# Ten TensorE products of constants taken out of six places behind the first scores

### What does this kernel compute?

```python
def _L0_ffn_ref(x, w_gate, w_up, w_down):
    gate = fp4_linear(x, w_gate)      # both operands quantised in blocks of 16
    y = fp4_linear(x, w_up)
    h = jax.nn.silu(gate) * y         # 512 x 352
    return fp4_linear(h, w_down)
...
# attention: 16 heads of 8, 4 groups of keys, causal softmax over 512 keys
scores = jnp.einsum('bhqd,bhkd->bhqk', q, k) * scale
...
x = x + 0.5 * _L0_ffn_ref(_layernorm(x, axis=-1), L0_ffn_w_gate, L0_ffn_w_up, L0_ffn_w_down)
x = x + _L0_attn_ref(_layernorm(x, axis=-1), L0_attn_w_qkv, L0_attn_w_o)
x = x + 0.5 * _L0_ffn_ref(_layernorm(x, axis=-1), L0_ffn_w_gate, L0_ffn_w_up, L0_ffn_w_down)
```

### What does the change do?

The six calls of `keep_clock` behind the first two scores are gone, with the wait that two of them carried. Nothing else moves.

```diff
-            transpose_k(1, s_v.done(2)); transpose_q(1); keep_clock(2, 6, s_kTe.done(1)); score(2, s_exp.done(0))
-            score(3); score(4, s_exp.done(1)); weigh(0, s_v.done(3)); transpose_k(2, s_exp.done(2)); transpose_q(2)
-            score(5, s_exp.done(3)); keep_clock(2, 2, s_kTe.done(2)); score(6, s_exp.done(4)); score(7)
-            weigh(1, s_pve.done(0)); score(8, s_exp.done(5)); score(9, s_exp.done(6)); weigh(2)
...
+            transpose_k(1, s_v.done(2)); transpose_q(1); score(2, s_exp.done(0)); score(3); score(4, s_exp.done(1))
+            weigh(0, s_v.done(3)); transpose_k(2, s_exp.done(2)); transpose_q(2); score(5, s_exp.done(3))
+            score(6, s_exp.done(4)); score(7); weigh(1, s_pve.done(0)); score(8, s_exp.done(5))
...
-            up(6, s_hcode.done(4)); centre_x1(3); keep_clock(2, 0); centre_attended(3); transpose_h(4)
-            residual(4, s_hid.done(6)); attended(0); keep_clock(1, 0); down(4); keep_clock(2, 0); transpose_x(7)
-            keep_clock(1, 0); gate(7); up(7); gate(8); up(8); gate(9, s_hcode.done(6)); up(9); transpose_h(5)
...
+            up(6, s_hcode.done(4)); centre_x1(3); centre_attended(3); transpose_h(4); residual(4, s_hid.done(6))
+            attended(0); down(4); transpose_x(7); gate(7); up(7); gate(8); up(8); gate(9, s_hcode.done(6)); up(9)
```

More of the change, by code:

```diff
@@ L997, in _ @@
             project(3); hide_keys(0); hide_keys(1, s_qTe.done(0), s_kTe.done(0)); score(0); score(1)
-            transpose_k(1, s_v.done(2)); transpose_q(1); keep_clock(2, 6, s_kTe.done(1)); score(2, s_exp.done(0))
-            score(3); score(4, s_exp.done(1)); weigh(0, s_v.done(3)); transpose_k(2, s_exp.done(2)); transpose_q(2)
-            score(5, s_exp.done(3)); keep_clock(2, 2, s_kTe.done(2)); score(6, s_exp.done(4)); score(7)
-            weigh(1, s_pve.done(0)); score(8, s_exp.done(5)); score(9, s_exp.done(6)); weigh(2)
-            centre_x1(0, s_exp.done(7)); centre_x1(1); score(10, s_exp.done(8))
+            transpose_k(1, s_v.done(2)); transpose_q(1); score(2, s_exp.done(0)); score(3); score(4, s_exp.done(1))
+            weigh(0, s_v.done(3)); transpose_k(2, s_exp.done(2)); transpose_q(2); score(5, s_exp.done(3))
+            score(6, s_exp.done(4)); score(7); weigh(1, s_pve.done(0)); score(8, s_exp.done(5))
+            score(9, s_exp.done(6)); weigh(2); centre_x1(0, s_exp.done(7)); centre_x1(1); score(10, s_exp.done(8))
             score(11, s_kn.done(3), s_pve.done(1)); weigh(3, s_exp.done(9)); centre_attended(0); centre_attended(1)
@@ L1009, in _ @@
             score(19, s_hid.done(5)); weigh(7); transpose_x(6, s_exp.done(17)); weigh(8); weigh(9); gate(6)
-            up(6, s_hcode.done(4)); centre_x1(3); keep_clock(2, 0); centre_attended(3); transpose_h(4)
-            residual(4, s_hid.done(6)); attended(0); keep_clock(1, 0); down(4); keep_clock(2, 0); transpose_x(7)
-            keep_clock(1, 0); gate(7); up(7); gate(8); up(8); gate(9, s_hcode.done(6)); up(9); transpose_h(5)
-            transpose_h(6, s_hid.done(8)); residual(5, s_silu.done(9)); attended(1); down(5); residual(6)
-            attended(2); down(6); transpose_h(7); transpose_h(8); transpose_h(9); residual(7); attended(3); down(7)
-            down(8); down(9)
+            up(6, s_hcode.done(4)); centre_x1(3); centre_attended(3); transpose_h(4); residual(4, s_hid.done(6))
+            attended(0); down(4); transpose_x(7); gate(7); up(7); gate(8); up(8); gate(9, s_hcode.done(6)); up(9)
+            transpose_h(5); transpose_h(6, s_hid.done(8)); residual(5, s_silu.done(9)); attended(1); down(5)
+            residual(6); attended(2); down(6); transpose_h(7); transpose_h(8); transpose_h(9); residual(7)
+            attended(3); down(7); down(8); down(9)
 _WEIGHTS = ["L0_attn_w_qkv", "L0_attn_w_o", "L0_ffn_w_gate", "L0_ffn_w_up", "L0_ffn_w_down"]
```

### What did one profiled run look like?

How to read it: one execution, slowest core, us unless ns; L and a number is a source line. 1 busy time by engine, 2 the same in 40 slices (tenths; PEclk the granted TensorE clock), 3 DMA queues, 4 the chain that set the end, 5 groups by cost and what they waited for, 6 DMA issues and landing times.

```text
span 69.6 us, 1409 instructions; the slowest of 8 cores (69.1 to 69.6 us)
## 1 busy us (share of the span) xinstructions
PE 62.6 (90%) x387; PEld 39.9 (57%) x387; DVE 57.3 (82%) x233; ACT 52.3 (75%) x127; POOL 39.2 (56%) x84
## 2 busy tenths in 40 slices
PE   0999987999999899999998999989999998899960
PEld 0989673544768688655352426347322377789850
DVE  0167999999999999999899698677988898989940
ACT  2458658865668998999999998899999597547300
POOL 5712889887765939833494902737920653484200
PEclk9999999999999999999999999999999999999999
DMA  0877100000000000000000000000000000010111
GB/s 0 218 123 212 29 10 0 0 0 5 0 14 5 0 0 0 0 0 0 0 0 0 5 0 0 9 0 0 0 0 0 0 0 9 0 38 0 36 39 38
DMA packets 2535, 1.38 MB, mean 20 GB/s; under 512 B 352, under 2 KB 2528, under 8 KB 2528
## 3 DMA queue, kind: packets, MB, share of 16 engines
q1 hardware_dynamic: 2384, 1.23, 6.8%
q10 hardware_dynamic: 144, 0.07, 0.5%
HBM read 1.03 MB, written 0.26 MB: 19 GB/s over the span
## 4 chain that ended last, share of the span: by engine, by line
PE 48%; DVE 21%; issue 10%; POOL 8%; ACT 5%; DMA 4%; DVEq 0%; POOLq 0%
PE psum L984 14%; PE psum L972 7%; PE psum L880 5%; PE psum L889 5%; PE psum L926 4%; DMA wraw<-in_L_ffn_w_gate 4%; POOL wa L336 4%; DVE psum L578 3%; PE psum L866 2%; PE psum L898 2%; PE psum L872 2%; POOL rstd L349 2%; POOL xq L342 2%; DVE qp L740 1%; PE psum L946 1%
## 5 line engine op out<-in xcount | busy, mean ns | idle before, releaser
L538 ACT ACTIVATE probs<-psum 128x1024 f32<-128x1024 f32 x20 | 19.2, 1026 | 0.3 <-PE psum L972 0.2
L827 PE MATMUL psum<-ident 128*128 128x128 f32 x52 | 10.6, 332 | 1.9 <-POOL ident L322 1.9
L984 PE MATMUL psum<-probs,v_sb 128*32 128x512 f32 x80 | 10.4, 603 | 0.2 <-issue 0.2
L827 PEld LDWEIGHTS psum<-ident 128*128 128x128 f32 x52 | 9.1, 242 | 2.5 <-POOL ident L322 1.9
L407 POOL TENSOR_SCALAR_AFFINE_SELECT probs<-probs 128x1024 f32<-128x1024 f32 x6 | 6.6, 1127 | 4.7 <-DVE kp L745 2.1
L336 POOL TENSOR_TENSOR ha<-h,hinv 128x352 f32<-128x352 f32 (+1 forms) x8 | 5.5, 691 | 3.6 <-DVE hinv L588 3.4
L880 PE MATMUL psum<-wT,xT 128*128 128x352 f32 (+2 forms) x20 | 7.0, 430 | 0.3
L349 POOL TENSOR_TENSOR rstd<-vareps,half 128x1 f32<-128x1 f32 x8 | 4.3, 550 | 4.7 <-ACT square L485 4.7
L889 PE MATMUL psum<-wT,xT 128*128 128x352 f32 (+2 forms) x20 | 6.7, 415 | 0.0
L972 PE MATMUL psum<-qT,kT 32*128 32x512 f32 x40 | 6.2, 493 | 0.1
L342 POOL TENSOR_TENSOR hq<-ht,hscale 128x352 f32<-128x352 f32 (+1 forms) x6 | 4.3, 722 | 3.1 <-DVE ht L604 3.1
(11 more groups left out here) (132 smaller groups left out, 159.0 us busy)
## 6 DMA issues: line engine op xcount, KB each, us to landing
out<-x_out SPq DMA_DIRECT2D x4, 64.0 KB, 1.6
wraw<-in_L_ffn_w_gate SPq DMA_DIRECT2D x1, 192.0 KB, 2.8
wraw<-in_L_ffn_w_up SPq DMA_DIRECT2D x1, 192.0 KB, 4.7
x<-x_in SPq DMA_DIRECT2D x3, 64.0 KB, 4.0
wraw<-in_L_ffn_w_down SPq DMA_DIRECT2D x1, 176.0 KB, 3.9
wqkv_sb<-in_L_attn_w_qkv SPq DMA_DIRECT2D x1, 96.0 KB, 3.7
x<-x_in ACTq DMA_DIRECT2D x1, 64.0 KB, 2.3
wo_sb<-in_L_attn_w_o SPq DMA_DIRECT2D x4, 16.0 KB
```

The costliest lines, as they stand in the source:

```text
L538: act.activation(probs[:, at:at + PAIR * J * P], psum[:, first:first + PAIR * 512], ACT.Exp, scale=ATT_SCALE).then_inc(s_exp.of(n), 1)
L827: pe.matmul(bank(place, P), ident[:, :], ident[:, :], start=True, stop=True)
L984: ins = pe.matmul(bank(PV_BANK[t])[g * ROWS:(g + 1) * ROWS, :], cols(v_sb, kt * G + g, ROWS), group_probs(m, g), start=m == FIRST_STEP[t], ...
```

### What were the times without the change?

| what | before |
|---|---|
| time, median of 3 (range) | 71.34 us (71.32 to 71.48) |
| the profiled execution's own time | 71.39 us |
| its span, slowest core (all cores) | 69.6 us (69.1 to 69.6) |
| busy: TensorE, VectorE, ScalarE, GpSimd | 90%, 82%, 75%, 56% |
| granted TensorE clock, mean of each core | 0.996 to 1.000 |
| the chain that ended last, by engine | TensorE 48%, VectorE 21%, no wait seen 10%, GpSimd 8%, ScalarE 5%, DMA 4% |
| products of constants (L827), all | 52 passes (two for each product), median 275 ns |
| those of the second place in the chain | 4 passes from 35.58 us, 0.64 us |
| TensorE busy, 56.0 to 60.6 us | 4.06 of 4.60 us |
| TensorE busy, 60.6 to 69.6 us | 6.58 of 9.00 us |

### What did the forecast say?

The prediction took waits for other engines' results, not the products, to bound the kernel: 0 us from eight products, at most 0.18 us at the second place. 71.34 less 0.0 to 0.2 gave 71.3 us, range 71.1 to 73.2.

### Faster or slower?

Run time went up by 1.8%.

The kernel after the change takes 72.67 us (four executions, 72.65 to 72.74) against 71.34 us (four executions as well, 71.32 to 71.48) before: ratio 1.018, 95% interval 1.0163 to 1.0196. It is 1.33 us slower.

What follows compares the result with a forecast made beforehand.

Steps and rivals of the forecast that it cites:

- The products cost nothing in five of the six places: First and last four places: waits for qT, oT, hT, xq and xT outlast the products; 0 us from eight products.
- two of the idle times that the prediction took from its rows: Last four places: TensorE stood idle 0.18 to 0.33 us each time although the products had been issued.
- At the second place 0.64 us of products stand on the chain of waits: Second place, the only one on the chain: without its products score(6) starts some 0.2 to 0.3 us sooner.
- the weighing behind it stays where it is: weigh(1) waits for VectorE's transpose of the weighed values, so it stays; at most 0.18 us of idle time given back.
- The clock holds without the products: TensorE's granted clock, at least 0.996 on every core before, keeps its level; the likeliest time stays 71.3 us.
- only with a quarter of the weight does it fall: Rival: the clock falls to 1.2 GHz somewhere behind 57 us, giving 73.3 us; a quarter of the weight.
- its sum: Whole kernel: 71.34 us less 0.0 to 0.2 us, likeliest 71.3 us.
- the idle stretches left behind are all short: Between 56.0 and 60.6 us, without the products, idle stretches of some 0.4 to 0.8 us follow each other.
- the way that the prediction had set aside as the less likely one: Behind 57 us: the clock falls to 1.2 GHz, adding some 2 us, 73.3 us; a quarter of the weight.
- TensorE's 4.06 us busy out of 4.60 us: Between 56.0 and 60.6 us TensorE is busy 4.06 us, and six of the ten products lie there.
- a third of the work behind 60.6 us runs at half the clock: TensorE works 6.58 us after 60.6 us; a third at half the clock adds some 2 us, giving 73.3 us.

### Why was the prediction wrong?

**The main cause.** Without the six products of the last four places, TensorE's clock falls from 2.4 to 1.2 GHz on some cores just where the last tile is computed without a gap, from about 61.55 to 64.95 us on core 7; that core's span went from 69.6 to 70.9 us, and the time from 71.34 to 72.67 us. With these six products put back alone the kernel took 71.34 us and no core fell in ten executions of eight cores each; with the four of the first two places put back alone it took 72.67 us, with one to four cores fallen in each execution. The kernel with all ten ran 39 more times beside these, and no core fell.

**The products cost nothing in five of the six places, as they fill waits that outlast them: right.** The cores that kept their clock had the same spans after the change as before, 69.1 to 69.7 us against 69.1 to 69.6 us. The first work behind the last four places was released by the same results of VectorE and ScalarE, and only TensorE's idle time in front of it grew, for instance from 0.18 to 0.63 us ahead of the transpose of xq on core 7. At the first place the scores behind it began at 32.27 us with and without the products. One reading was off: two of the idle times that the prediction took from its rows, 0.28 us ahead of oT's product and 0.33 us ahead of xT's, are those of the weight loads, and the products of constants had ended only 0.09 and 0.14 us before that work began. The conclusion holds all the same.

**At the second place 0.64 us of products stand on the chain of waits, but the weighing behind it stays where it is: right.** The score behind it started 0.21 us sooner and the weighing at the same 36.76 us; it waited for VectorE's transpose of the weighed values. Being on the chain was no evidence of cost here, since another releaser ended at nearly the same moment.

**The clock holds without the products, and only with a quarter of the weight does it fall: here the prediction failed.** It named the mechanism, but its sum has no term for the clock: it took the clock to hold because the idle stretches left behind are all short. They are: 0.37 to 0.63 us was measured. That did not hold the clock. The 72.67 us came by the way that the prediction had set aside as the less likely one, and not by its sum of 71.3 us. What changed is how much TensorE worked in total: between 56 and 61 us core 7's TensorE was busy 4.40 us before and 2.99 us after, and in every one of the four executions after the change some cores fell. The prediction had what warned of it, TensorE's 4.06 us busy out of 4.60 us from 56.0 us on and the six products that lay in that stretch, and did not subtract the one from the other. It also left out what the metric does with a chance: a core fell in 13 of 32 cases, but the slowest of eight had a fallen core in 4 of 4 executions.

**If the clock falls, a third of the work behind 60.6 us runs at half the clock and adds some 2 us: the mechanism right, the size off.** The last tile lost 1.58 us up to its last transposes of h, and 0.23 us came back behind them, where TensorE used to wait for the other engines. Less 0.06 us of an earlier start that is 1.29 us. The stretch at half the clock lasted 3.4 us, in which TensorE does what takes it 1.7 us at the full clock: that is a quarter of the 6.58 us of work that the prediction had counted behind 60.6 us, not a third, and the 0.23 us that came back had not been thought of.

**What decides whether it holds.** Three f32 products held the clock when they stood just ahead of the last tile, in the waits for xq and xT, and equally well when they stood earlier, before centre_attended(3) and down(4) (71.34 us both, ten executions each, no core fallen). Six bf16 products held it too (71.32 us), although they add only 0.34 us of busy TensorE between 56 and 61 us where the six f32 ones add 1.34 us (core 0); three bf16 ones did not (72.60, 72.82, 72.63 and 71.31 us). The longest idle time was 0.63 us with the three early f32 products, which held, and 0.54 us with the three bf16 ones on a core that fell. So neither the position nor the longest idle time in the stretch explains the outcome; the amount of work put back does, as an order of these runs. Whether busy time or the number of TensorE's passes is what counts, and over how long a stretch, is not shown: both give the same order from 56 to 61 us. Which cores fall, when equal work precedes on all of them, stays open: no run here shows what they differ in.

### What carries over to other kernels?

Six products that feed nothing stood in waits for free here and were still worth 1.3 us. Before such a product is removed, add up what is left of TensorE's work over the stretch ahead of its next dense work, not only the length of the gaps, and expect the worst core to decide. Look at the granted clock core by core and in short windows: a core's mean of 0.976 hides 3.4 us at 0.50. And products on the chain of waits cost nothing where, as here, another engine's result arrives at about the same moment.

### What was not expected of the hardware?

- The clock fell although no idle time of TensorE in the stretch ahead was longer than 0.63 us. It fell at different moments on the fallen cores of one execution: about 60.95 us on core 4 and 61.55 us on core 7, and was back at about 64.35 and 64.95 us. Core 4, windows after the change:

```profile
57.50:60.90 3.40, 1.92 (x13) 1.00 0.07 19
60.90:61.00 0.10, 0.10 (x2) 0.68 0.00 0
61.00:61.50 0.50, 0.50 (x5) 0.50 0.00 0
...
64.20:64.40 0.20, 0.20 (x3) 0.63 0.00 0
64.40:64.80 0.40, 0.40 (x6) 1.00 0.00 0
```

- It came back by itself under the dense work of the last tile, on both cores after about 3.4 us, in time for the last passes to run at full speed. All 28 fallen cores of the kernel after and the experiments have the same mean clock, 0.976.
- The six short products, whose passes add 0.34 us of busy TensorE (3.31 against 2.97 us from 56 to 61 us on core 0), turned 13 fallen cores of 32 into none of 80.
